# Three GRU layers over small graphs: every fourth column per block, one DMA back for the nodes, five more states by DRAM, another order of the items

### What is the reference?

```python
h = maximum(layernorm(x), 0)                      # x: (64, 128, 128) f32
A = (adj != 0)                                    # (64, 128, 128)
for i in range(3):
    m = einsum('bnd,de->bne', h, weight[i])
    aggr = einsum('bst,bsd->btd', A, m)
    gi, gh = aggr @ w_ih.T + b_ih, h @ w_hh.T + b_hh      # each splits into r, z, n
    r, z = sigmoid(gi_r + gh_r), sigmoid(gi_z + gh_z)
    n = tanh(gi_n + r * gh_n)
    h = (1 - z) * n + z * h
return x + h
```

### Which lines change?

- A block of VectorE's transpose now takes every fourth column (`p (a s i)`) instead of 32 neighbouring ones.
- A state of layer 1 or 2 is written to DRAM in runs of 32 elements (64 bytes) instead of 256, and comes back by one DMA in whole rows of 1024 elements instead of four DMAs with runs of 32.
- SyncE waits for the landing of the four writes, and issues the read, in the step of the writes; for layers 1 and 2 at once, for layer 0 behind the other loads of that step. Each of the four writes has its own semaphore.
- The states (2,7), (2,9), (2,10), (2,11) and (2,12) go by DRAM too.
- From group 7 on an item of layer 3 comes one place later relative to the others. An item (3,g) then follows (2,g) by 7 steps in the middle, where it followed by 4.

```diff
+LATE = 7
 ORDER = ([(1, 0), (1, 1), (1, 2), (2, 0), (1, 3), (2, 1), (3, 0)]
-         + [i for g in range(4, GROUPS) for i in ((1, g), (2, g - 2), (3, g - 3))]
-         + [(2, GROUPS - 2), (2, GROUPS - 1)] + [(3, g) for g in range(GROUPS - 3, GROUPS)])
+         + [i for g in range(4, LATE) for i in ((1, g), (2, g - 2), (3, g - 3))]
+         + [(1, LATE), (2, LATE - 2)]
+         + [i for g in range(LATE + 1, GROUPS) for i in ((1, g), (2, g - 2), (3, g - 4))]
+         + [(2, GROUPS - 2), (3, GROUPS - 4), (2, GROUPS - 1)] + [(3, g) for g in range(GROUPS - 3, GROUPS)])
...
-BOUNCED_STATES = [(1, g) for g in range(4, GROUPS - 1)]
+BOUNCED_STATES = [(1, g) for g in range(4, GROUPS - 1)] + [(2, g) for g in (7, 9, 10, 11, 12)]
...
             def write_flipped(what):
                 k = BOUNCE_NO[what]
                 sp.wait_ge(s_flip, k + 1)
                 for j in range(GPG):
-                    sp.dma_start(bounce[k].rearrange("(i d) (j x) -> j d i x", i=GPG, j=GPG)[j],
-                                 flipped[j * Q:(j + 1) * Q, k % SLOTS, :].rearrange("d (i x) -> d i x", i=GPG)
-                                 ).then_inc(s_landed[k % SLOTS], 16)
+                    src = flipped[j * Q:(j + 1) * Q, k % SLOTS, :]
+                    if what[0] == 0:
+                        sp.dma_start(bounce[k].rearrange("(s i j x) -> j s i x", i=GPG, j=GPG, x=2 * N // GPG)[j],
+                                     src.rearrange("s (i x) -> s i x", i=GPG)).then_inc(s_landed[k % SLOTS][j], 16)
+                    else:
+                        sp.dma_start(bounce[k].rearrange("(s t j d) -> j s t d", s=Q, j=GPG, d=Q)[j],
+                                     src.rearrange("s (t d) -> s t d", d=Q)).then_inc(s_landed[k % SLOTS][j], 16)

             def read_back(what):
...
-                dst = nodes[:, layer, g % SLOTS, :].rearrange("p (a j d) -> p j a d", j=GPG, d=Q)
-                for j in range(GPG):
-                    sp.dma_start(dst[:, j], bounce[k].rearrange("p (j a d) -> j p a d", j=GPG, d=Q)[j]
-                                 ).then_inc(landed(what)[0], 16)
+                sp.dma_start(nodes[:, layer, g % SLOTS, :], bounce[k].rearrange("(p c) -> p c", p=P)
+                             ).then_inc(landed(what)[0], 16)
...
             def step(m, back):
-                for what in sorted(at_step(FLIP, m - 1), key=BOUNCE_NO.get):
-                    read_back(what)
+                flips = sorted(at_step(FLIP, m), key=BOUNCE_NO.get)
+                for what in flips:
+                    write_flipped(what)
+                for what in flips:
+                    if what[0] > 0:
+                        read_back(what)
                 if back[2] is not None and back[2][0] == LAYERS:
                     store(back[2][1])
-                for what in sorted(at_step(FLIP, m), key=BOUNCE_NO.get):
-                    write_flipped(what)
                 for g in at_step(LOAD_X, m):
...
                 for g in at_step(LOAD_X_TURNED, m):
                     load_x_turned(g)
+                for what in flips:
+                    if what[0] == 0:
+                        read_back(what)
...
                 dve.transpose(flipped[:, k % SLOTS, :].rearrange("p (i a s) -> p i a s", i=GPG, s=Q),
-                              src.rearrange("p (a i d) -> p i a d", i=GPG, d=Q)).then_inc(s_flip, 1)
+                              src.rearrange("p (a s i) -> p i a s", i=GPG, s=Q)).then_inc(s_flip, 1)
```

More of the change, by code:

```diff
@@ L166, in build @@
         flipped = sb("flipped", [P, SLOTS, 2 * N], F16)
-        bounce = nc.dram_tensor("bounce", [len(BOUNCES), P, 2 * N], F16, kind="Internal").ap()
+        bounce = nc.dram_tensor("bounce", [len(BOUNCES), P * 2 * N], F16, kind="Internal").ap()
         u16 = sb("u16", [P, 2, 2, N], F16)
@@ L176, in build @@
         s_x = [sem(f"s_x{i}") for i in range(X_SLOTS)]
-        s_adj, s_xt, s_store, s_landed = (
-            [sem(f"{n}{i}") for i in range(SLOTS)] for n in ("s_adj", "s_xt", "s_store", "s_landed"))
+        s_adj, s_xt, s_store = (
+            [sem(f"{n}{i}") for i in range(SLOTS)] for n in ("s_adj", "s_xt", "s_store"))
+        s_landed = [[sem(f"s_landed{i}_{j}") for j in range(GPG)] for i in range(SLOTS)]
         s_back = [[sem(f"s_back{layer}_{i}") for i in range(SLOTS)] for layer in range(LAYERS)]
@@ L258, in landed @@
             ahead = [b for b in BOUNCES[:BOUNCE_NO[what] + 1] if b[0] == layer and b[1] % SLOTS == g % SLOTS]
-            return s_back[layer][g % SLOTS], 16 * len(ahead) * (1 if layer == 0 else GPG)
+            return s_back[layer][g % SLOTS], 16 * len(ahead)
         def wait_parts0(eng, g, c=1):
@@ L302, in read_back @@
                 layer, g = what
-                sp.wait_ge(s_landed[k % SLOTS], (k // SLOTS + 1) * GPG * 16)
+                for j in range(GPG):
+                    sp.wait_ge(s_landed[k % SLOTS][j], (k // SLOTS + 1) * 16)
                 if layer == 0:
                     wait_before(sp, s_kept, done(1, g - SLOTS))
-                    sp.dma_start(parts[:, 0, g % SLOTS, :], bounce[k]).then_inc(landed(what)[0], 16)
+                    sp.dma_start(parts[:, 0, g % SLOTS, :], bounce[k].rearrange("(p c) -> p c", p=P)
+                                 ).then_inc(landed(what)[0], 16)
                     return
                 wait_before(sp, s_agg, done(layer + 1, g - SLOTS))
-                dst = nodes[:, layer, g % SLOTS, :].rearrange("p (a j d) -> p j a d", j=GPG, d=Q)
-                for j in range(GPG):
-                    sp.dma_start(dst[:, j], bounce[k].rearrange("p (j a d) -> j p a d", j=GPG, d=Q)[j]
-                                 ).then_inc(landed(what)[0], 16)
+                sp.dma_start(nodes[:, layer, g % SLOTS, :], bounce[k].rearrange("(p c) -> p c", p=P)
+                             ).then_inc(landed(what)[0], 16)
             def store(g):
@@ L834, in flip @@
                     src = parts[:, layer, g % SLOTS, :]
-                wait_before(dve, s_landed[k % SLOTS], k // SLOTS * GPG * 16)
+                for j in range(GPG):
+                    wait_before(dve, s_landed[k % SLOTS][j], k // SLOTS * 16)
                 dve.transpose(flipped[:, k % SLOTS, :].rearrange("p (i a s) -> p i a s", i=GPG, s=Q),
-                              src.rearrange("p (a i d) -> p i a d", i=GPG, d=Q)).then_inc(s_flip, 1)
+                              src.rearrange("p (a s i) -> p i a s", i=GPG, s=Q)).then_inc(s_flip, 1)
             def step(m, back):
```

### What does the profiler show before the change?

The page is one execution under the profiler, slowest core; times in us unless marked ns, Lnnn a source line. Parts: engine busy times, 40 slices in busy tenths (PEclk is TensorE's granted clock), DMA queues, the critical chain, the costliest instruction groups (busy, mean ns, idle before and its releaser), DMA issues. The chain is left out here.

```text
span 241.5 us, 4712 instructions
## 1 busy us (share of the span) xinstructions
PE 231.6 (96%) x1487; PEld 120.9 (50%) x1487; DVE 202.0 (84%) x425; ACT 194.2 (80%) x328; POOL 160.9 (67%) x173
## 2 busy tenths in 40 slices
PE   7899989999999999999999999999999999999981
PEld 2454545554455555455454555454454555554530
DVE  2999999797989989797979899797969678585786
ACT  2699788999899898889899898889876786776662
POOL 1857768897987968686868859676748265344521
PEclk9999999999999999999999999999999999999997
DMA  6845340206668385555739494656465372701012
GB/s 228 313 150 159 121 130 4 88 7 181 207 142 193 102 180 127 78 170 93 187 92 208 95 190 117 112 136 92 109 116 137 91 130 45 130 3 43 3 45 87
DMA packets 69689, 29.22 MB, mean 121 GB/s; under 512 B 48416, under 2 KB 60064, under 8 KB 69664
## 3 DMA queue, kind: packets, MB, share of 16 engines
q1 hardware_dynamic: 69376, 28.32, 48.4%
q10 hardware_dynamic: 288, 0.59, 0.7%
HBM read 18.94 MB, written 9.96 MB: 120 GB/s over the span
## 5 line engine op out<-in xcount | busy, mean ns | idle before, releaser
L978 POOL TENSOR_TENSOR kept<-z_sb,state 128x512 f32<-128x512 f32 (+1 forms) x48 | 60.8, 1266 | 58.2 <-ACT z_sb L557 50.7
L574 ACT ACTIVATE ps_n<-ps_n,w_hid_sb,back_scale 128x512 f32<-128x512 f32 x47 | 35.3, 751 | 31.1 <-PE ps_n L450 31.0
L752 DVE SCALAR_TENSOR_TENSOR ps_n<-z_sb,ps_n 128x512 f32<-128x512 f32 x47 | 32.4, 689 | 25.5 <-ACT ps_n L574 25.4
L557 ACT ACTIVATE z_sb<-ps_z,gate_bias,back_scale 128x512 f32<-128x512 f32 x48 | 37.4, 779 | 1.4 <-PE ps_z L356 1.4
L984 POOL TENSOR_TENSOR parts<-state,parts 128x512 f16<-128x512 f32 x32 | 37.3, 1165 | 1.4 <-ACT parts L586 1.4
L564 ACT ACTIVATE r_sb<-ps_r,gate_bias,back_scale 128x512 f32<-128x512 f32 x48 | 37.1, 772 | 0.2 <-PE ps_r L356 0.2
L745 DVE SCALAR_TENSOR_TENSOR ps_n<-ps_n,bhn_scaled,r_sb 128x512 f32<-128x512 f32 x48 | 36.0, 751 | 0.0
L738 DVE SCALAR_TENSOR_TENSOR u<-ps_u,u 128x512 f16<-128x512 f32 x48 | 32.7, 681 | 0.1
L539 ACT ACTIVATE normed<-x_all,shift,inv_std 128x128 f32<-128x128 f32 x64 | 27.8, 501 | 5.4 <-POOL shift L955 5.4
L580 ACT ACTIVATE u<-ps_u 128x512 f16<-128x512 f32 x48 | 28.9, 603 | 1.9 <-PE ps_u L397 1.8
L396 PE MATMUL ps_u<-adj_one,nodes 128*128 128x128 f16 x192 | 26.6, 219 | 0.0
(11 more groups left out here) (113 smaller groups left out, 541.7 us busy)
## 6 DMA issues: line engine op xcount, KB each, us to landing
bounce<-flipped SPq DMA_DIRECT2D x88, 64.0 KB, 2.1
x_all<-in_x_n SPq DMA_DIRECT2D x16, 256.0 KB, 3.4
adj_int<-in_adj SPq DMA_DIRECT2D x16, 256.0 KB, 4.0
x_turned<-in_x_f SPq DMA_DIRECT2D x16, 256.0 KB, 3.6
out_h<-result SPq DMA_DIRECT2D x15, 256.0 KB, 2.9
parts<-bounce SPq DMA_DIRECT2D x11, 256.0 KB, 2.7
nodes<-bounce SPq DMA_DIRECT2D x44, 64.0 KB, 3.2
w_in_sb<-in_w_in ACTq DMA_DIRECT2D x1, 384.0 KB, 4.6
```

The costliest lines, as they stand in the source:

```text
L557: act.activation(z_sb[:, n % 2, :], ps_z[n % 2][:, :], ACT.Sigmoid, bias=gate_bias[:, Z:Z + 1], scale=back_scale[:, Z:Z + 1]).then_inc(s_z, 1)
L574: act.activation(to[:, cols], bank[:, cols], ACT.Tanh, bias=bias_ih[:, NN:NN + 1], scale=back_scale[:, NN:NN + 1]).then_inc(s_tanh, 1)
L752: dve.scalar_tensor_tensor(out=ps_n[n % 2][:, :], in0=z_sb[:, n % 2, :], scalar=1.0, in1=ps_n[n % 2][:, :], op0=ALU.subtract, op1=ALU.mult ...
L978: pool.tensor_tensor(kept[:, n % 2, cols], z_sb[:, n % 2, cols], state[:, layer - 1, g % SLOTS, cols], ALU.mult).then_inc(s_kept, 1)
```

### How fast was the old version?

| what | before |
|---|---|
| time, median of three runs | 243.12 us |
| time of the profiled execution | 243.3 us |
| span of the profiled execution | 241.5 us |
| TensorE busy (matmul) | 231.6 us, 96% |
| VectorE, ScalarE, GpSimd busy | 84%, 80%, 67% |
| transposes of states by TensorE (L458) | 168, 12.8 us busy |
| copy of a turned state by ScalarE (L592) | 15, 1.04 us each |
| block transpose of VectorE (L836) | 22, 1.235 us each |
| one of four DMAs `bounce<-flipped`, issue to landing | median 2.1 us |
| one of four DMAs `nodes<-bounce`, issue to landing | median 3.2 us |
| DMA packets under 512 B | 48416 of 69689 |

### What was predicted before the run?

TensorE was taken to bound the kernel from about 60 to 230 us: 243.1 - 2.2 - 0.2 = 240.7 us, with 0.6 us allowed for SyncE's delay; forecast 241.3 us, range 239.3 to 246.0.

### Faster or slower?

Change in run time: +8.0%.

The changed kernel takes 263.46 us (median of four runs, 262.02 to 266.08) where the kernel before takes 243.42 us in the same comparison: ratio 1.0804, 95% interval 1.0774 to 1.0834. It is slower by about 20 us; 241.3 us was forecast.

A forecast was written before the change was run, and what follows sets the result against it.

The forecast's parts named there:

- TensorE is the bound, and five states less are worth 2.2 us: TensorE, about 60 to 230 us: always busy; dropping five states' transposes saves 0.44 us each, 2.2 us.
- The further 0.2 us forecast for the tail: At the tail, state (2,14) need no longer be turned in a hurry, worth perhaps 0.2 us.
- VectorE and ScalarE can take over the work of the five states, and reading every fourth column costs nothing: ScalarE loses five 1.04 us copies; VectorE gains five 1.235 us transposes, fits its idle time; every-fourth-column reads cost it nothing.
- SyncE needs 15.8 us for three items: SyncE's list: layer-0 bounce 4.0 us, two later states 10.6, store and load 1.2; 15.8 us against 12.7.
- 2.39 us for four: SyncE's issue of a later state's four small-run writes, taken as equal to today's small reads: 2.39 us.
- 3.66 us for layer 0: A layer-0 bounce holds SyncE 3.66 us until its writes land, plus 0.34 for the read: 4.0 us.
- I allow 0.6 us for it in the likeliest case: Part of SyncE's delay around (2,9) to (2,12) that may reach TensorE: 0.6 us allowed.
- SyncE fell back by 3 us in each of three rounds: Around (2,9) to (2,12), SyncE's list falls back about 3 us in each of three rounds.
- 6 us to spare: A state has some 6 us spare between its flip and its use four steps later.
- the way to a slower kernel: Small writes land slowly, lag outgrows spare time near the tail; TensorE waits about 5 us for `nodes`, giving 246 us.

### Why was the prediction wrong?

**The main cause.** SyncE issues its DMAs from one list, in order, and that list became the slowest part of the kernel. A state of layer 1 or 2 that goes by DRAM holds it for 5.9 us or more (about 2.9 us to issue four writes, some 2.6 us to wait until they have landed, 0.33 us to issue the read). Where two such states, one bounce of layer 0, a store and a load fall on three items, the list takes 17.3 to 19.5 us, and TensorE needs 13.0 us. The list falls back from the first of the five states on, (2,7), and from 160 us to the tail TensorE waits five times for the nodes of a state, 12.7 us in all. When SyncE issued a step's writes first and read the states of the step before behind them, with the same DMAs, the kernel went from 262.8 us (the median of its three closest runs) to 247.35 us. When the five states were instead turned on TensorE again, it took 246.07 us. The other loss, 2.7 us, is the new order's, and is told further down.

**TensorE is the bound, and five states less are worth 2.2 us: right.** A step with a turned state takes 4.78 us and one without 4.33 us, so 0.45 us each, as forecast from 0.44. In the changed kernel it shows at once where a state is no longer turned (item 26, for one, takes 4.35 us, and 4.78 where the same order turns the state). At the end nothing is left of it. The further 0.2 us forecast for the tail did not come: from item 19 to the last, the kernel before takes 127.06 us and the new order alone 127.03.

**VectorE and ScalarE can take over the work of the five states, and reading every fourth column costs nothing: right.** The block transpose takes 1.234 us, as before. With the five states turned again, the kernel with the new blocks and layout is 0.1 us from the kernel that has the new order alone.

**SyncE needs 15.8 us for three items: right in kind, too small.** The sum was 4.0 for a bounce of layer 0, 5.3 for each of two later states, and 1.2 for a store and a load. Measured from one store to the next (160.95 to 178.24 us): 4.5 for layer 0, 5.9 twice, and 0.95, so 17.3 us; other rounds have up to 5.8 us for layer 0 and up to 7.2 for a state. The prediction read the issue of the small writes off the small reads, 2.39 us for four; they mostly took 2.8 to 3.0. It read its 3.66 us for layer 0 off the writes of a later state (121.45 to 125.11 us before the change); those of layer 0 went out at 129.66 and their read at 133.79, so 4.1 us, and 4.5 with the read. And it set the sum against 12.7 us for three items, a distance in the list, where TensorE takes 13.0.

**"I allow 0.6 us for it in the likeliest case", for the part of SyncE's delay that reaches TensorE: the step that failed.** By the prediction's own numbers SyncE fell back by 3 us in each of three rounds, 9 us in all, with 6 us to spare. So by its own numbers some 3 us were left over, and only 0.6 were put into the forecast, without a reason. It also left out the round of (2,7), which came before those three. Measured, four rounds with two later states and a bounce of layer 0 are 4.3 to 6.5 us longer than TensorE's 13.0. In all, six rounds (127.39 to 229.07 us) take the list 101.7 us where TensorE needs 78.0. Of these 23.7 us TensorE lost 19.9 (the sum is below), so nearly all came through, and not a small part. Waiting for `nodes` had been named as the way to a slower kernel, but near the tail and at 5 us; it began at item 31 of 48 and came to 12.7 us (five times, 1.8 to 3.3 us).

**The clock was left out.** This is TensorE in the changed kernel around its first wait, from the timeline (start, duration, instruction, idle time before it):

```profile
159.99 0.38 PE L373 MATMUL ps_z<-u,w_lo 128*128 128x512 f16 x1
163.65 0.23 PE L413 MATMUL ps_u<-adj_one,nodes 128*128 128x128 f16 x1 [3.28 <-DMA nodes<-bounce]
...
164.81 0.63 PE L373 MATMUL ps_r<-parts,w_lo 128*128 128x512 f16 x1
165.23 0.63 PE L364 MATMUL ps_z<-parts,w_hi 128*128 128x512 f16 x1
...
168.17 0.38 PE L467 MATMUL ps_n<-u,w_lo 128*128 128x512 f16 x1
168.38 0.38 PE L364 MATMUL ps_r<-u,w_hi 128*128 128x512 f16 x1
```

And two stretches of the same kernel, the granted clock third from the end:

```profile
164.00:168.00 4.00, 4.00 (x16) 1.56 (x14) 1.84 (x2) 1.36 (x3) 0.46 (x1) 0.57 0.54 128
212.00:216.00 4.00, 3.79 (x17) 1.97 (x18) 1.84 (x2) 0.60 (x1) 0.00 (x0) 0.57 0.49 50
```

After 3.28 us of idling, products start 0.42 us apart instead of 0.21: the engine runs at 1.2 GHz instead of 2.4. It does so again behind the waits of 2.96 and 2.81 us, and not behind the two of 1.82 and 1.85 us. Each time TensorE's work takes about 1.7 us longer (a granted clock of 0.57 over 4 us is 0.43 x 4), 5 us in all. That these 5 us lengthen the kernel is not shown, and the runs speak against most of it. With the old layout, one run had a mean granted clock of 0.975 and a span of 265.3 us, the other 0.999 and 263.8: some 6 us of clock, but 1.5 us of span. Of the changed kernel, the run at 0.988 had a span of 261.0 us, and one at 0.976 had 260.2. It fits that SyncE's list set the pace there, so that a faster TensorE would mostly have waited longer. The Trainium skill, "TensorE: Matmul & The Clock Gate", section "HAM oscillation — how this bites in real kernels", tells of a kernel whose waits for DMA let the clock fall again and again; this trace agrees in kind, as three of its five waits for `nodes` were followed by 1.2 GHz.

**The new order of the items was taken as free, and costs 2.7 us.** This is the second cause. The order alone, put into the kernel before, takes 245.95 us against 243.2. Much of VectorE's side work (statistics, adjacency, flips of layer 0) is scheduled by the place of its group's layer-1 item, and from group 8 on that place is one step earlier. So side work moved into earlier steps that were already full, on an engine that was busy 17.37 of 20 us there before and 19.57 after (80 to 100 us). At the step that lost most, VectorE finished 2.4 us later: 0.4 us of this was the added statistics, and 1.7 us were two operations that took two to three times as long beside GpSimd. The Trainium skill, "SBUF — State Buffer", section "Who interferes with whom", has VectorE and GpSimd share a pair of ports, so that an instruction of VectorE with two operands in SBUF can be held up by one of GpSimd that reads SBUF. The trace agrees for `kept<-kept,x_turned`: 1.64 us against 0.67, from 82.02 us on, while an operation of GpSimd with an operand of 512 columns in SBUF ran from 81.77 to 83.12. That the ports are its cause was not tested apart.

**The sum.** On the traces' spans, 262.0 - 241.5 = 20.5 us. The order gives 2.8 (the changed kernel with the five states turned has 244.3). The five turns give back 2.2. The full list then has to account for 17.7 + 2.2 = 19.9 us: 12.7 us of waits for `nodes`, 0.6 for `parts`, about 5 of slower products at the low clock, and 1.6 more. About 1.0 of that belongs to the six waits, since the idle time in a row leaves out 0.16 us each (the starts around the first are 3.66 us apart instead of 0.22, against an idle time of 3.28). This says how TensorE spent the 19.9 us. Their cause is the list, as the two changes that took the load off it show.

**What stays open.** With the writes issued first, the kernel has no full list and 2.2 us less work on TensorE, and is still not faster than with the five states turned (247.35 against 246.07 us). Its trace shows 2.3 us of waits for `nodes`, three times: twice around items 19 to 22 and once at the tail. The reads were issued late rather than slow to land. TensorE went on 3.1, 2.8 and 3.2 us after their issue (104.26, 118.75 and 206.93 us), near the median of 3.1 us from issue to landing, and for the first two the changed kernel had issued the same reads at 102.96 and 116.08 us. Behind the next step's flip and writes a read goes out later. How much busier DMA engines (up to 0.85 of the time later on) delay the landing of the writes was not separated. Whether a place for the read between these two would remove the waits, and whether the five states would pay with the order's loss removed, was not tried.

### What carries over to other kernels?

- Add up the queue that issues the DMAs like any other engine: issues, plus each wait for a landing that stands in its list. Where its rounds are longer than those of the bound engine, only the time to spare is absorbed, once; here 19.9 of 23.7 us came through.
- A wait for a landing belongs behind the next independent issues. Here that one move was worth about 15 us, while the side of DRAM on which the small pieces fell was worth under 4. The read must not go too far back either: three reads behind the next step's writes came too late, for 2.3 us.
- Where side work is scheduled relative to an item, reordering the items reorders it too: look at what lands in the fullest steps of the second busiest engine.

### What did the runs show of the hardware that was not expected?

- In the changed kernel three waits of 2.8 to 3.3 us were each followed by a stretch at 1.2 GHz, and two of 1.8 us were not. The length alone does not decide it: in the kernel with the old layout, waits of 2.00 and 2.06 us were followed by such a stretch, and one of 2.35 us was not.
- Issuing four writes of 64 KB mostly cost SyncE 1.8 to 1.9 us with 512-byte pieces in the old places, 2.5 us with 512-byte pieces in the new places, and 2.8 to 3.0 us with 64-byte pieces. One read of 256 KB in whole rows cost 0.33 us.
- `adj_one<-adj_int` on VectorE took 0.38 to 1.40 us in the changed kernel, for the same shape; before it was 0.38 to 0.75 us.
